# Graph attention on eight cores: the order of loads and of the second LayerNorm in the opening

## What was changed

The first stack is filled head by head (three transfers a head), each head has a semaphore of its own, and a score waits only for its head. The first stack and the other adj tiles are issued ahead of x of sample 1, and wo comes after that. Statistics and normalisation of sample 1 leave VectorE's opening: the statistics go to slots 6, 8, 10 and 12, the normalisations to slots 14, 16, 18 and 20. ScalarE rounds three tiles of hT ahead of the first weights, copies the first v tile ahead of rounding wk, and rounds wo in slot 9. VectorE's LayerNorm of sample 0 is interleaved by tile, and GpSimd's steps follow.

```diff
@@ -54,12 +54,16 @@
 LAST_O_PLAN = {0: (114, 116, 123, 128), 1: (119, 121, 124, 132), 2: (125, 126, 133, 134), 3: (125, 127, 138, 140),
                4: (131, 131, 135, 141)}
 
+NORM_PLAN = ((6, 14), (8, 16), (10, 18), (12, 20))
+
 HT_PLAN = ((26, 26, 29), (27, 27, 30), (31, 31, 33), (33, 32, 34))
 
 INVERT_AT, SPREAD_AT, COPY_R_AT, NORMALISE_AT, ROUND_O_AT = 4, 5, 6, 7, 7
 SPLIT_LAST_AT = 8
 
 WEIGH_AT = 5
+
+ROUND_WO_AT = 9
 
 WARM_UP = 11
 
@@ -78,7 +82,7 @@
     SLOTS = B * UNITS
     STEPS = 3 * KT
     HALF_SCALE = 0.5 * float(D) ** -0.5
-    STACK_DMAS = 3 * PER
+    STACK_DMAS = 3
     assert (B, N, D, HD, NT, KT, PER, CHUNKS, CU) == (2, 512, 512, 32, 4, 4, 4, 4, 16)
 
     with ExitStack() as ctx:
@@ -135,7 +139,7 @@
         w_first_in = {k: sem(f"w{k}_first_in") for k in "qk"}
         w_in = {k: sem(f"w{k}_in") for k in "qkvo"}
         resid_in = [sem(f"resid_in{nt}") for nt in range(NT)]
-        stack_in = sem("stack_in")
+        stack_in = [sem(f"stack_in{j}") for j in range(PER)]
 
         w_first_hi = {k: sem(f"w{k}_first_hi") for k in "qk"}
         w_first_lo = {k: sem(f"w{k}_first_lo") for k in "qk"}
@@ -327,10 +331,10 @@
                 if n >= 2:
 
                     sp.wait_ge(scores, (n - 1) * CU)
-                for row, parts in enumerate((slice(1, 3), slice(0, 3, 2), slice(1, 4, 2))):
-                    for j in range(PER):
+                for j in range(PER):
+                    for row, parts in enumerate((slice(1, 3), slice(0, 3, 2), slice(1, 4, 2))):
                         sp.dma_start(f(qk_stack[n % 2][row * HD:(row + 1) * HD, :, j, :]),
-                                     f(qk_parts[j * HD:(j + 1) * HD, parts, :])).then_inc(stack_in, 16)
+                                     f(qk_parts[j * HD:(j + 1) * HD, parts, :])).then_inc(stack_in[j], 16)
 
             def load_residual(s, nt):
                 if s == 0:
@@ -353,14 +357,14 @@
             load_qk("q", wq, 1, CHUNKS, w_in["q"])
             load_qk("k", wk, 1, CHUNKS, w_in["k"])
             load_adj(0, 0)
-            load_vo("o", wo)
+            fill_stack(0, 0)
+            for nt in range(1, NT):
+                load_adj(0, nt)
 
             sp.wait_ge(hT_made, NT)
             for nt in range(NT):
                 load_x(1, nt)
-            fill_stack(0, 0)
-            for nt in range(1, NT):
-                load_adj(0, nt)
+            load_vo("o", wo)
             fill_stack(0, 1)
             fill_stack(0, 2)
             fill_stack(0, 3)
@@ -488,8 +492,9 @@
             def make_scores(g):
                 s, c, nt, j = unit(g)
                 n = s * CHUNKS + c
-                if g % CU == 0:
-                    pe.wait_ge(stack_in, (n + 1) * STACK_DMAS * 16)
+                if nt == 0:
+
+                    pe.wait_ge(stack_in[j], (n + 1) * STACK_DMAS * 16)
                 if g > AHEAD:
 
                     pe.wait_ge(neg_a, g - AHEAD)
@@ -677,24 +682,28 @@
                 cols = o_tile[:, nt, first:end]
                 nc.vector.tensor_tensor(cols, o_bank(s, i), cols, ALU.add).then_inc(out_done, 1)
 
-            for nt in range(NT - 1):
-                row_stats(0, nt)
+            row_stats(0, 0)
+            row_stats(0, 1)
             normalise(0, 0)
-            row_stats(0, NT - 1)
+            row_stats(0, 2)
+            normalise(0, 1)
+            row_stats(0, 3)
+            normalise(0, 2)
+            split_hT(0, 0)
+            normalise(0, 3)
             for nt in range(1, NT):
-                normalise(0, nt)
-            for nt in range(NT):
                 split_hT(0, nt)
             split_w("v")
             split_q(0, 0)
             split_k(0, 0)
-            for nt in range(NT):
-                row_stats(1, nt)
-            for nt in range(NT):
-                normalise(1, nt)
             for slot in range(SLOTS + CU + PER):
                 if slot < SLOTS:
                     add_adj_and_max(slot)
+                for nt in range(NT):
+                    if slot == NORM_PLAN[nt][0]:
+                        row_stats(1, nt)
+                    if slot == NORM_PLAN[nt][1]:
+                        normalise(1, nt)
                 if 0 <= slot - COPY_LAG < SLOTS and not copied_by_act(slot - COPY_LAG):
                     copy_pT(slot - COPY_LAG)
                 for i in finish_at(slot, INVERT_AT):
@@ -744,7 +753,8 @@
             def parts_free(n):
 
                 if n:
-                    act.wait_ge(stack_in, n * STACK_DMAS * 16)
+                    for j in range(PER):
+                        act.wait_ge(stack_in[j], n * STACK_DMAS * 16)
 
             def round_q(s, c):
                 act.wait_ge(q_made, s * CHUNKS + c + 1)
@@ -797,17 +807,17 @@
                     act.wait_ge(v_made, B * NT)
                 nc.scalar.activation(oT_hi[s][:, c, cols], oT[:, cols], ACT.Copy).then_inc(oT_hi_done, 1)
 
+            for nt in range(3):
+                round_hT(0, nt)
             round_first_w("q")
             round_first_w("k")
-            for nt in range(NT):
-                round_hT(0, nt)
+            round_hT(0, 3)
             round_w("v")
             round_q(0, 0)
             round_k(0, 0)
             round_w("q")
+            copy_v(0, 0)
             round_w("k")
-            copy_v(0, 0)
-            round_w("o")
             copy_v(0, 1)
             copy_v(0, 2)
             copy_v(0, 3)
@@ -816,6 +826,8 @@
                     exponentials(slot)
                 if 0 <= slot - COPY_LAG < SLOTS and copied_by_act(slot - COPY_LAG):
                     copy_pT(slot - COPY_LAG)
+                if slot == ROUND_WO_AT:
+                    round_w("o")
                 for i in finish_at(slot, COPY_R_AT):
                     copy_r(i)
                 for i in finish_at(slot, ROUND_O_AT):
@@ -888,10 +900,10 @@
             split_first_w("q")
             split_first_w("k")
             split_w("q")
-            for half in range(2):
-                inverse_deviation(1, 2 * half, 2)
             split_w("k")
+            inverse_deviation(1, 0, 2)
             split_w("o")
+            inverse_deviation(1, 2, 2)
             for i in range(len(finishes)):
                 repeat_r(i)
                 if finishes[i][0] < last:
```

## The program it belongs to

```python
h = jnp.maximum(_layernorm(x), 0.0)
q, k, v = split_heads(h @ Wq.T), split_heads(h @ Wk.T), h @ Wv.T   # v split too
a = jnp.einsum('bhnd,bhmd->bhnm', q, k) * D ** (-0.5) + (adj + adj)[:, None]
row_nonzero = jnp.any(a != 0, axis=-1, keepdims=True)
a = jnp.where(row_nonzero, a, -jnp.inf)
p = jax.nn.softmax(a, axis=-1)          # NaN rows become 0
o = jnp.einsum('bhnm,bhmd->bhnd', p, v)
return x + o.transpose(0, 2, 1, 3).reshape(B, N, D) @ Wo.T
```

## The kernel as it stood

| what | us |
|---|---|
| time, median of 3 (lowest to highest) | 244.28 (244.17 to 245.06) |
| profiled execution, span of the slowest core | 244.8 |
| spans of the eight cores in it | 237.2 to 244.8 |
| TensorE matmul busy | 227.9 (93%) |
| VectorE busy | 171.4 (70%) |
| ScalarE busy | 165.4 (68%) |
| GpSimd busy | 38.2 (16%) |

### One profiled run, no edit

One profiled execution on the slowest core, in us unless ns is written; L12 is line 12 of the kernel. 1 busy time (PEld: TensorE's weight loads), 2 busy tenths in 40 slices (PEclk: granted clock), 3 DMA queues, 4 the chain that ended last, 5 costly groups with the idle time before them and its releaser, 6 DMA issues.

```text
span 244.8 us, 4880 instructions; the slowest of 8 cores (237.2 to 244.8 us)
## 1 busy us (share of the span) xinstructions
PE 227.9 (93%) x1674; PEld 179.9 (74%) x1674; DVE 171.4 (70%) x426; ACT 165.4 (68%) x384; POOL 38.2 (16%) x42
## 2 busy tenths in 40 slices
PE   7589582999999999999999999999999999999995
PEld 7478462788787677777877877787777877678784
DVE  2572169695875995588878695878867569879543
ACT  2266400389987997576779768767668697879640
POOL 2535049200012001200120012001200120013000
PEclk9799977699999999999999999999999999999999
DMA  6998995046280064000039407801821077400013
GB/s 147 213 324 270 192 195 117 0 116 146 64 193 3 0 149 112 0 4 0 3 94 216 124 0 164 247 20 25 207 73 46 0 174 208 136 3 3 0 47 131
DMA packets 13321, 25.49 MB, mean 104 GB/s; under 512 B 2160, under 2 KB 2416, under 8 KB 13040
## 3 DMA queue, kind: packets, MB, share of 16 engines
q1 hardware_dynamic: 13296, 25.17, 41.4%
HBM read 10.49 MB, written 2.10 MB: 51 GB/s over the span
## 4 chain that ended last, share of the span: by engine, by line
PE 81%; DMA 8%; SPq 4%; ACT 3%; issue 1%; DVE 1%; DVEq 0%
PE t_ps L505 22%; PE proj_ps L394 21%; PE s_ps L497 13%; PE o_ps L534 12%; PE proj_ps L473 7%; DMA qk_stack<-qk_parts 5%; DMA pT<-in_wq 3%; SPq L332 3%; PE s_ps L473 2%; PE s_ps L394 1%; PE t_ps L515 1%; PE s_ps L412 1%; ACT pT L779 1%; ACT ring L766 1%; SPq L308 1%
## 5 line engine op out<-in xcount | busy, mean ns | idle before, releaser
L766 ACT ACTIVATE ring<-ring,neg_max 128x512 f32<-128x512 f32 x128 | 92.1, 720 | 33.2 <-DVE neg_max L623 32.9
L623 DVE CUSTOM_DVE_ANT_0 ring<-s_ps,adj_sb 128x512 f32<-128x512 f32 x128 | 85.2, 683 | 7.1 <-PE s_ps L497 7.0
L505 PE MATMUL t_ps<-ident,ring 128*128 128x128 f32 x512 | 76.8, 272 | 0.9 <-ACT pT L779 0.9
L505 PEld LDWEIGHTS t_ps<-ident,ring 128*128 128x128 f32 x512 | 62.8, 140 | 16.6 <-issue 1.6
L497 PE MATMUL s_ps<-qk_stack 96*128 96x512 f32 x128 | 61.4, 484 | 5.5 <-DMA qk_stack<-qk_parts 5.5
L636 DVE COPY pT<-t_ps 128x512 f32<-128x512 f32 x59 | 40.7, 690 | 29.4 <-PE t_ps L505 28.3
L779 ACT ACTIVATE pT<-t_ps 128x512 f32<-128x512 f32 x69 | 40.4, 587 | 8.5 <-PE t_ps L505 8.3
L497 PEld LDWEIGHTS s_ps<-qk_stack 96*128 96x128 f32 x128 | 24.6, 192 | 12.4 <-DMA qk_stack<-qk_parts 6.0
L869 POOL TENSOR_TENSOR r_row<-r_small 128x512 f32<-128x512 f32 (+2 forms) x10 | 8.7, 872 | 128.9 <-DVE r_small L653 128.9
L766 ACT ACTIVATION_READ_ACCUMULATOR ring<-ring,neg_max 128x1 f32 x128 | 24.4, 191 | 0.0
L581 DVE BATCH_NORM_STATS2 stats<-rows 128x6 f32<-128x512 f32 x8 | 5.6, 694 | 15.4 <-DMA rows<-in_x 15.4
(11 more groups left out here) (102 smaller groups left out, 304.3 us busy)
## 6 DMA issues: line engine op xcount, KB each, us to landing
qk_stack<-qk_parts SPq DMA_DIRECT2D x96, 128.0 KB, 2.3
rows<-in_x SPq DMA_DIRECT2D x8, 256.0 KB, 11.4
adj_sb<-in_adj SPq DMA_DIRECT2D x8, 256.0 KB, 8.0
v_first<-in_x SPq DMA_DIRECT2D x8, 256.0 KB, 3.3
out<-v_first SPq DMA_DIRECT2D x7, 256.0 KB, 2.1
pT<-in_wv SPq DMA_DIRECT2D x1, 1024.0 KB, 10.9
pT<-in_wo SPq DMA_DIRECT2D x1, 1024.0 KB, 19.2
pT<-in_wq SPq DMA_DIRECT2D x1, 768.0 KB, 12.6
```

Source lines behind the costliest of these rows:

```text
L505: mm = nc.tensor.transpose(t_bank("p", g)[:, m * P:(m + 1) * P], ring[:, g % RING, m * P:(m + 1) * P], ident[:, :])
L623: nc.vector.tensor_tensor_reduce(ring[:, g % RING, :], s_ps[:, g % (AHEAD + 1), :], adj_sb[:, nt, :], -2.0, 3e38, ALU.add, ALU.min, neg_ma ...
L766: nc.scalar.activation(ring[:, g % RING, :], ring[:, g % RING, :], ACT.Exp, bias=neg_max[:, g % UNITS:g % UNITS + 1], scale=-1.0, accum_ou ...
```

## Forecast, written ahead of the run

The prediction took the kernel around the change to be bound by a transfer, the late first stack, not by an engine. Its sum was 244.3 - 12.7 (wait) - 0.5 (opening) + 4.5 (slots) = 235.6 us, range 231.5 to 239.5.

## On the chip

Change in run time: -2.8%.

The kernel after takes 237.28 us (median of 4, 237.01 to 237.94) against 244.22 us before (median of 4, 242.33 to 245.06): ratio 0.972, 95% interval 0.967 to 0.977. It is faster, by 6.9 us. Disturbed executions are left out of every comparison here; for the last experiment that leaves a single execution of the changed kernel.

The account below looks back on a forecast made before the run.

Parts of the forecast that it names:

- ScalarE's rounding of wo as a hold on v: Opening: TensorE, no longer held by ScalarE's rounding of wo, ends v at about 30 us.
- The term of the wait: Up to the first transposes of probabilities: TensorE gets there at 37.3 us instead of 50.02, 12.7 us earlier.
- The start: Opening: rounding hT ahead of the weights may give 0.5 us more.
- The slots: Slots 6 to 20: second sample's LayerNorm (7.4 to 9 us, some 5 fit) and rounding wo (1.9) lose 4.5 us.
- The feared collision: Slots: four normalisations at 4.15 us beside GpSimd's split, 15 us lost, time about 246; held unlikely, slower 0.02.
- the base: Whole kernel: 244.3 us, the time before, from which the savings were subtracted and to which the slots' loss was added.

Follow-up runs that it names:

- the last experiment: Kernel after, with SyncE's order, the order within the stack and the single wait for twelve transfers as in the kernel before; engines' lists unchanged: 244.6 us, one execution.

## Review

### Why the prediction was right in its direction and range, and where it erred

The prediction said 235.6 us, range 231.5 to 239.5; the kernel takes 237.28, where the kernel before takes 244.22.

**Main cause.** The gain is that TensorE no longer stands still for the first q/k stack. Of 6.3 us by which the mean span of the cores fell (240.2 to 233.9), 5.0 are the stretch from the first v product to the first score (17.2 to 12.2 us), and 2.4 the stretch behind it (8.4 to 6.0), which in the kernel before ran partly at half the TensorE clock (granted 0.50 from 40 to 45 us on core 1, after 5.5 us idle) and on core 0 partly waited for VectorE. 1.3 more come ahead of it, 0.2 up to score 10; 2.4 are lost between scores 10 and 16, and 0.2 behind them. These shares are of one profiled execution of each kernel, and the one of the kernel before was longer than most. That the stack is the cause is shown by taking it back: with the old issue order, the old fill and one wait for twelve transfers, but every engine's list as in the new kernel, the kernel took 244.6 us (one execution), and the first two stretches were back at 17.8 and 8.2 us.

**Two protections against the same wait.** The new kernel guards TensorE's first score twice: the stack is issued ahead of wo and x, and a score waits only for its own head. The prediction gave the whole credit to the issue order. Either part removes most of the wait by itself: the new order with one wait for all heads gave 237.3 us, the old order with a wait per head 239.0, both 237.3, neither 244.6. The two are not to be added. A rival that looked confirmed by the 239.0 us of the old order (that emptying the openings of VectorE and ScalarE was what paid) fell with the 244.6 of neither: those moves alone gave 1.4 us ahead of the first v product (19.4 to 18.0), lost 2.4 between scores 10 and 16, and left the wait.

**But the moves are the condition for the order.** With the second sample's LayerNorm left in VectorE's opening the kernel took 248.5 us, since VectorE waited 17.5 us for x before its first score tile. With all engine lists as before and only the issue order changed it took 254.6: ScalarE waited 18.5 us for wo ahead of a copy of v, and TensorE 16.7 for that copy. The prediction had named ScalarE's rounding of wo as a hold on v (on core 1 of the kernel before it kept TensorE idle for 2.47 us, with a clock of 0.68 from 30 to 35 us behind it), but it had not seen that both loads were safe to delay only because their users moved as well.

**The term of the wait: right for its core.** 12.7 us were forecast from core 1's rows, up to the first transposes. On core 1 the two stretches shrank by 10.0 (22.3 to 12.2) and 2.7 us (8.7 to 6.0). The prediction had counted 38 matmuls and six scores at full clock, 10.1 us, between the third v tile and the first transposes; on core 1 of the new kernel this took 9.9 (28.41 to 38.34).

**The start: wrong sign on that core.** 0.5 us were expected from rounding hT ahead of the weights. Core 1 reached its first v product 1.2 us later (18.87 to 20.09): its granted clock was 0.60 in 10 to 15 us and 0.72 in 15 to 20, against 0.73 and 1.00 in the kernel before. The mean of the cores came 1.3 us earlier, and so in all six kernels with the new lists of the engines (17.8 to 18.4 us, against 19.3 and 19.4 in the two with the old ones); how much of it the rounding gives, no run separates. The profile after shows cores at 1.000 reaching it at 16.7 to 17.1 us, and those below 1 later, at 18.0 to 20.1: this is now most of what sets the slowest core apart.

**The slots: forecast at nearly twice their cost.** 4.5 us were forecast for what LayerNorm and the rounding of wo cost inside the slots. From the first transposes to the end the cores lost 2.4 us as a mean, and 2.3 to 2.5 each. One reason is a misread row of the kernel before: the 0.97 us taken for one normalisation covered two instructions (x2), so one costs about 0.5.

```profile
34.67 0.97 DVE L588 TENSOR_SCALAR rows<-rows,mean_var,rstd 128x512 f32<-128x512 f32 x2
```

In the slots the four normalisations took 0.54 to 0.85 us, and with statistics (0.69 + 0.18 each) the four tiles cost 6.0 us, not 7.4 to 9. The loss lies in two places: TensorE waits 1.69 us for a copy by ScalarE, which was rounding wo for 1.91, and starts score 14 1.9 us late; score 16 comes 0.5 late again. With wo rounded by GpSimd 0.9 of the 2.4 us came back in this stretch, with LayerNorm taken out 0.9 too, and in the first of these ScalarE then waited 2.0 us for the refill of the stack. How the rest divides between the rounding, LayerNorm and that refill was not settled.

**The feared collision did not come.** The prediction's way to a slower kernel was four normalisations at 4.15 us each, from two that took 8.30 us in the kernel before while GpSimd split wk and wo. In the kernel after, GpSimd split wo from 48.97 to 53.54 us and the first normalisation ran at 53.24, in 0.58 us, meeting only the last 0.3 us of it; the other three, behind the split, took 0.54 to 0.85. The Trainium skill describes in "SBUF — State Buffer" (Who interferes with whom) a pair of ports that VectorE and GpSimd share under an exclusive lock. The runs agree with it. In the kernel before and in the one with only the order of transfers changed, the two normalisations beside the splits took 3.6 and 4.8 us on every core and ended within 0.5 us behind the split that each stood beside; with LayerNorm in VectorE's opening and no split beside it, the same two took 0.54 and 0.55 us. In the slots the price can come back: with wo rounded by GpSimd, one core's first normalisation met the last 1.2 us of the split and took 1.48 us.

**The step that failed: the base.** Savings read from core 1 of one profiled execution (9.2 us there, 244.8 to 235.6) were subtracted from the median time, as if that core were the usual slowest one. It was an unlucky core of an unlucky execution: its stretch to the first score was 22.3 us where the mean was 17.2. Other executions of the kernel before had their slowest core at 240.1 to 242.3 us, at times of 241.9 to 244.1, so the time is about 1.8 us above the slowest span, and 244.8 stands for a time of some 246.6, above all four measured (242.3 to 245.1). The kernel after: 235.6 us in the profile, 237.4 in time. The measured gain, 6.9 us, lies between the mean core's 6.3 and core 1's 9.2. On core 1 the slots were 2.2 us too dear (4.5 against 2.3) and the start 1.7 too generous (0.5 against -1.2), and the base was some 2.3 too generous; these errors partly cancel, and the forecast came out 1.7 us low. That it lies so near is in part luck.

### What to carry to other kernels

A transfer that an engine is about to wait for should not be queued behind loads with slack, but before a load is delayed, look in every engine's list for the first instruction that needs it: what stands behind that instruction is delayed with it (248.5 and 254.6 us here, against 237.3 with the users moved too). Where a wait has two remedies, test each alone and neither: the run that puts back only one of them shows little and points at the wrong cause. When a gain is read from the slowest core's trace, look how the same stretch went on the other cores before subtracting it from the median time.

### What the runs showed of the hardware

- How late a queued transfer lands differs from core to core: in the kernel before the twelve transfers of the first stack landed 2.9 to 4.3 us from issue on core 0 and 8.7 to 12.4 on core 1, and the stretch to the first score took 13.8 to 22.3 us with the same instructions; it took 12.2 on every core once nothing had to be waited for. The spread of the spans fell from 7.6 to 3.4 us.
- A stand-still of TensorE can cost more than its length. In the kernel before the granted clock of core 1 was 0.68 from 30 to 35 us after 2.5 us idle and 0.50 from 40 to 45 after 5.5 us idle; on core 0 it stayed 1.00 from 35 to 40 after 1.4 us idle, and was 0.68 from 45 to 50 after two more stand-stills of 1.5 and 1.0 us. With LayerNorm in VectorE's opening it was 0.50 from 40 to 50 us, the window with the 8.3 us of idleness and the restart, and 0.85 from 50 to 60.
- VectorE's normalisation of a 128 x 512 tile took 0.51 to 0.55 us alone, and 3.6 or 4.8 us while GpSimd subtracted two weight tiles of 128 x 1536 or 128 x 2048.
- GpSimd rounded the 128 x 2048 weight tile in 1.89 us, ScalarE in 1.91; the subtraction of the same size took GpSimd 4.57.
